# First stage: transfers by need, half 0 of the rows ahead of half 1, residual of x on GpSimd in pieces

## What was changed

The loads of the first stage are ordered x half 0, first weights (`wm` 0:2D), x half 1, then the small ones; the rest of `wm` is issued by ScalarE once x half 0 has landed. The layernorms run half 0 through both norms ahead of half 1 on DVE, ScalarE and GpSimd. TensorE transposes tile by tile as rows are normalised; the gate rows' product (`mod` 2) moves behind half 0's transposes and into a `T` bank; `first_proj(0)` moves ahead of half 1's transposes; the fillers are redistributed. The residual of x is made by GpSimd alone, in four pieces of two tiles, in the steps of pairs 1 to 4 (product at block 0, sum at block 8), and `w1`, `w2` are loaded in step 5 instead of step 1. The guard of the gates is computed from a copy in SBUF.

```diff
-BEFORE_MOD, BEFORE_H, BEFORE_C = 14, 24, 4
+BEFORE_MOD, BEFORE_REST, BEFORE_H, BEFORE_DOWN, BEFORE_C, BEFORE_PROJ, BEFORE_H1 = 22, 18, 4, 2, 6, 4, 6
...
+RESIDUAL_FROM = 1
...
 def m_order():
-    units = [("mod", 0, 0), ("mod", 0, 1), ("mod", 0, 2)]
+    units = [("mod", 0, 0), ("mod", 0, 1)]
     for half, first in ((0, range(1)), (1, range(1, 3))):
...
     for half in range(NHALF):
-        units += [("turn_h", k, half) for k in range(KD)]
+        units += [("turn_h", k, half) for k in range(KD)] + [("mod", 0, 2)] * (half == 0)
     units += [(what, 0, 3) for what in ("proj", "swap")]
...
 HALVES = [range(half * TPH, (half + 1) * TPH) for half in range(NHALF)]
-NORMS = [("x", 0), ("x", 1), ("h", 0), ("h", 1)] + [("x1", q) for q in range(QUARTERS)]
-NORM_TILES = HALVES + HALVES + [range(q * TPQ, (q + 1) * TPQ) for q in range(QUARTERS)]
+NORMS = [("x", 0), ("h", 0), ("x", 1), ("h", 1)] + [("x1", q) for q in range(QUARTERS)]
+NORM_TILES = [HALVES[0], HALVES[0], HALVES[1], HALVES[1]] + [range(q * TPQ, (q + 1) * TPQ) for q in range(QUARTERS)]
...
             sem(n) for n in ("normed_x", "centred", "modulated", "shifted", "normed_h", "normed"))
-        gated_h, base_done = [sem(f"gated_h{half}") for half in range(NHALF)], sem("base_done")
+        gates_done, gated_h, base_done = sem("gates_done"), sem("gated_h"), sem("base_done")
...
-            for half in range(NHALF):
+            def load_x(half):
                 sp.dma_start(xt[:, half * TPH:(half + 1) * TPH, :],
...
+            load_x(0)
+            sp.dma_start(wm[:, :, 0:2 * D], w_mod[:, :, 0:2 * D]).then_inc(wm_first_in, 16)
+            load_x(1)
             for dst, src in ((ident[:, :], ident_in), (ln_t[:, :], ln_cols), (wd[:, :, :, :], w_down)):
...
                     finish(p - 1)
-                if p == 1:
-                    sp.wait_ge(base_done, 2)
+                if p == RESIDUAL_FROM + QUARTERS:
+                    sp.wait_ge(base_done, QUARTERS)
                     sp.dma_start(w1_sb[:, :, :], w1).then_inc(w12_in, 16)
...
-            def turn_h(k, half):
-                bank = t_bank("turn_h", k, half)
-                pe.wait_ge(normed_h, (half + 1) * TPH)
+            def turn_h(half):
+                banks = [t_bank("turn_h", k, half) for k in range(KD)]
                 for c in range(TPH):
-                    mm = pe.transpose(bank[:, c * P:(c + 1) * P],
-                                      nbuf[:, TPH * half + c, k * P:(k + 1) * P], ident[:, :])
-                mm.then_inc(t_ready, 1)
+                    pe.wait_ge(normed_h, half * TPH + c + 1)
+                    for k in range(KD):
+                        mm = pe.transpose(banks[k][:, c * P:(c + 1) * P],
+                                          nbuf[:, TPH * half + c, k * P:(k + 1) * P], ident[:, :])
+                        if c == TPH - 1:
+                            mm.then_inc(t_ready, 1)
...
                 bank = m_bank("c", kind, half)
-                pe.wait_ge(t_used, T_AT["turn_h", KD - 1, half] + 1)
                 for k in range(KD):
+                    pe.wait_ge(t_used, T_AT["turn_h", k, half] + 1)
                     mm = pe.matmul(bank[:, :], wd[:, k, kind, :], hT[:, k, half * HALF:(half + 1) * HALF],
...
             mod_row(m_bank("mod", 0, 0), slice(0, 2 * D), 0).then_inc(m_ready, 1)
+            keep_clock(BEFORE_REST)
             pe.wait_ge(wm_rest_in, 16)
...
             mm.then_inc(m_ready, 1)
-            bank = m_bank("mod", 0, 2)
-            mod_row(bank, slice(0, D), 2 * D)
-            mod_row(bank, slice(D, 2 * D), 5 * D).then_inc(m_ready, 1)
...
             pe.wait_ge(low_in, 16 * LOW)
-            for half in range(NHALF):
-                for k in range(KD):
-                    turn_h(k, half)
-                if half == 0:
-                    keep_clock(BEFORE_C)
-                else:
-                    first_proj(0)
-                for kind in (1, 0):
-                    down(kind, half)
+            turn_h(0)
+            bank = t_bank("mod", 0, 2)
+            mod_row(bank, slice(0, D), 2 * D)
+            mod_row(bank, slice(D, 2 * D), 5 * D).then_inc(t_ready, 1)
+            keep_clock(BEFORE_DOWN)
+            for kind in (1, 0):
+                down(kind, 0)
+            keep_clock(BEFORE_C)
+            first_proj(0)
+            keep_clock(BEFORE_H1)
+            turn_h(1)
+            keep_clock(BEFORE_PROJ)
+            for kind in (1, 0):
+                down(kind, 1)
             for n in range(1, 4):
...
             act.dma_start(c_sb[:, :], c_cols).then_inc(c_in, 16)
-            act.dma_start(wm[:, :, 0:2 * D], w_mod[:, :, 0:2 * D]).then_inc(wm_first_in, 16)
-            act.dma_start(wm[:, :, 2 * D:6 * D], w_mod[:, :, 2 * D:6 * D]).then_inc(wm_rest_in, 16)
             act.wait_ge(c_in, 16)
             act.activation(e_c[:, :], c_sb[:, :], ACT.Exp, scale=-1.0).then_inc(exp_c, 1)
+            act.wait_ge(x_in[0], 16)
+            act.dma_start(wm[:, :, 2 * D:6 * D], w_mod[:, :, 2 * D:6 * D]).then_inc(wm_rest_in, 16)
...
-            for t in range(FIRST_H, NT):
-                act.wait_ge(shifted, NORMS.index(("x", t // TPH)) + 1)
-                act.activation(hbuf[:, t, :], xt[:, t, :], ACT.Identity, bias=shift[:, t:t + 1],
-                               scale=rstd[:, t:t + 1]).then_inc(normed_x, 1)
+            def normalised_x(half):
+                act.wait_ge(shifted, NORMS.index(("x", half)) + 1)
+                for t in HALVES[half][FIRST_H:]:
+                    act.activation(hbuf[:, t, :], xt[:, t, :], ACT.Identity, bias=shift[:, t:t + 1],
+                                   scale=rstd[:, t:t + 1]).then_inc(normed_x, 1)
+            normalised_x(0)
             normalised_h(0)
             take_turned(0)
+            normalised_x(1)
+            act.activation(mod_rows[:, 2:4, :], filled("mod", 0, 2)[:, :].rearrange("p (n d) -> p n d", d=D), ACT.Copy)\
+                .then_inc(t_used, 1)
+            take_c(0)
             normalised_h(1)
-            take_c(0)
             take_turned(1)
...
+            first_high(0)
             act.activation(rot[:, 1, HALF:S], filled("proj", 0, 3)[:, :], ACT.Copy).then_inc(t_used, 1)
...
-            first_high(0)
             first_high(1)
...
-            for norm in NORMS[:2]:
+            def residual(step):
+                piece = step - RESIDUAL_FROM
+                tiles = slice(TPQ * piece, TPQ * (piece + 1))
+                return xres[:, tiles, :], hbuf[:, tiles, :], xt[:, tiles, :]
+            def gate(step):
+                if step == RESIDUAL_FROM:
+                    pool.wait_ge(gates_done, 1)
+                base, h, _ = residual(step)
+                pool.tensor_tensor(base, h, mod_rows[:, 2:3, :].broadcast_to([P, TPQ, D]), ALU.mult).then_inc(gated_h, 1)
+            def add_x(step):
+                base, _, given = residual(step)
+                pool.wait_ge(gated_h, step - RESIDUAL_FROM + 1)
+                pool.tensor_tensor(base, base, given, ALU.add).then_inc(base_done, 1)
+            for norm in NORMS[:3]:
                 inverse_root(norm)
             split_pair(0)
-            for norm in NORMS[2:4]:
-                inverse_root(norm)
             pool.wait_ge(w_swap_in, 16)
...
-            tiles = slice(TPH, NT)
-            pool.wait_ge(m_used, M_AT["mod", 0, 2] + 1)
-            pool.tensor_tensor(xres[:, tiles, :], hbuf[:, tiles, :],
-                               mod_rows[:, 2:3, :].broadcast_to([P, TPH, D]), ALU.mult).then_inc(gated_h[1], 1)
-            pool.wait_ge(gated_h[1], 1)
-            pool.tensor_tensor(xres[:, tiles, :], xres[:, tiles, :], xt[:, tiles, :], ALU.add).then_inc(base_done, 1)
+            inverse_root(NORMS[3])
...
                         split_pair(p + 2)
+                    if 0 <= p - RESIDUAL_FROM < QUARTERS and i == 0:
+                        gate(p)
+                    if 0 <= p - RESIDUAL_FROM < QUARTERS and i == NT:
+                        add_x(p)
                     if p == NP - 1 and i in ROOT_AT:
...
-            def statistics(norm, src):
+            def statistics(norm, src, between=None):
...
                     dve.bn_stats(stats[:, t, :], src[:, t, :]).then_inc(stats_done, 1)
+                if between:
+                    between()
                 dve.wait_ge(stats_done, tiles_until(norm))
...
-            def modulate_first():
-                for t in range(FIRST_H):
+            def modulate(half):
+                first, rest = HALVES[half][:FIRST_H], HALVES[half][FIRST_H:]
+                for t in first:
                     dve.scalar_tensor_tensor(out=hbuf[:, t, :], in0=xt[:, t, :], scalar=mv[:, t, 0:1],
                                              in1=mod_rows[:, 1, :], op0=ALU.subtract, op1=ALU.mult).then_inc(centred, 1)
-                for t in range(FIRST_H):
+                for t in first:
                     dve.wait_ge(centred, t + 1)
...
-            def modulate(tiles, between=None):
-                n = len(tiles)
```

(73 more changed lines are left out.)

## The computation

```python
# per batch: x [1024, 256], c [256]; S=1024, D=256, 16 heads of 64, ranks 128, hidden 1024
sa, ca, ga, sb, cb, gb = (silu(c) @ wmod).reshape(6, 256)
ga = (2 * (ga >= 0) - 1) * max(|ga|, 0.25);  gb likewise
h = layernorm(x) * (1 + ca) + sa
# _L0_attn_ref(h):
n = layernorm(h) * ln_scale + ln_bias
c_q, c_kv = n @ w_down_q.T, n @ w_down_kv.T
q, k, v = c_q @ w_up_q.T, c_kv @ w_up_k.T, c_kv @ w_up_v.T      # per head
q, k = rope(q), rope(k)
o = softmax(q k^T / 8) v
x = x + ga * (o @ w_out.T + h)
h = layernorm(x) * (1 + cb) + sb
# _L0_ffn_ref(h): low-rank terms m1, m2 made of tokens 1 to 16 of h
f = gelu(h @ W1.T + scale * h @ m1^T + b1);  out = f @ W2.T + scale * f @ m2^T + b2
x = x + gb * out
```

## The kernel as it stood

| | before |
|---|---|
| time, median of 3 | 511.37 us |
| the profiled execution: its own time, span of its slowest core | 513.87 us, 512.1 us |
| spans of the cores | 500.7 to 512.1 us |
| busy: PE, PEld, DVE, ACT, POOL | 97%, 60%, 65%, 46%, 66% |
| 0 to 15 us of the span: PE, DVE, ACT, POOL busy; granted clock | 9.74, 5.53, 2.00, 3.89 us; 0.81 |
| 15 to 30 us | 14.70, 12.53, 6.46, 5.45 us; 0.74 |
| 30 to 45 us | 14.25, 13.21, 6.49, 12.21 us; 1.00 |
| 115 to 168 us (about pair 1) | 52.69, 39.50, 26.28, 42.33 us; 1.00 |
| 221 to 274 us (about pair 3) | 52.70, 40.07, 26.65, 45.14 us; 1.00 |

### Its profile

The page is one execution under the profiler, slowest core; times in us unless marked ns, Lnnn a source line. Parts: engine busy times, 40 slices in busy tenths (PEclk is TensorE's granted clock), DMA queues, the critical chain, the costliest instruction groups (busy, mean ns, idle before and its releaser), DMA issues.

```text
span 512.1 us, 7883 instructions; the slowest of 8 cores (500.7 to 512.1 us)
## 1 busy us (share of the span) xinstructions
PE 495.7 (97%) x2848; PEld 308.1 (60%) x2848; DVE 332.3 (65%) x597; ACT 237.8 (46%) x473; POOL 337.6 (66%) x273
## 2 busy tenths in 40 slices
PE   5999889999999999999999999999999999999997
PEld 5866455545544555555455555555544757899997
DVE  4788677568767776875777678587661129474432
ACT  1355534544554464454445545544545152743640
POOL 3269157796898798789788879977999655211100
PEclk8699989999999999999999999999999899788887
DMA  8500200001601200110120100011003000000001
GB/s 238 159 0 0 105 0 2 1 2 43 216 2 41 54 1 14 31 51 2 43 52 2 43 25 19 2 43 44 0 7 121 0 2 0 2 0 22 1 22 41
DMA packets 12550, 18.59 MB, mean 36 GB/s; under 512 B 5728, under 2 KB 9312, under 8 KB 12000
## 3 DMA queue, kind: packets, MB, share of 16 engines
q1 hardware_dynamic: 11568, 16.45, 10.5%
q10 hardware_dynamic: 944, 1.64, 1.0%
HBM read 12.66 MB, written 1.11 MB: 27 GB/s over the span
## 4 chain that ended last, share of the span: by engine, by line
PE 79%; DVE 6%; DMA 5%; ACT 3%; issue 3%; POOL 2%; ACTq 1%; POOLq 0%
PE O L710 19%; PE T L675 13%; PE M L441 10%; PE M L485 6%; PE M L533 5%; PE T L559 5%; PE T L680 5%; PE M L559 5%; DVE mxp L1144 4%; DMA mrows<-top 3%; DMA VS<-in_w_mod 2%; PE T L468 2%; ACT Pt L874 2%; POOL acc L1022 2%; PE T L500 1%
## 5 line engine op out<-in xcount | busy, mean ns | idle before, releaser
L1022 POOL TENSOR_TENSOR acc<-acc,Pt 128x512 f32<-128x512 f32 x192 | 243.8, 1291 | 50.1 <-ACT Pt L874 40.4
L1144 DVE TENSOR_REDUCE mxp<-M 128x1 f32<-128x512 f32 x256 | 162.2, 683 | 69.7 <-PE M L485 69.4
L874 ACT ACTIVATE Pt<-T 128x512 f32<-128x512 f32 x256 | 134.7, 600 | 107.2 <-PE T L680 106.2
L710 PE MATMUL O<-Pt,Vp 128*64 128x512 f32 x512 | 123.9, 605 | 0.0
L710 PEld LDWEIGHTS O<-Pt,Vp 128*64 128x64 f32 x512 | 31.1, 136 | 58.5 <-issue 46.2
L485 PE MATMUL M<-k_high,q_high 64*128 64x512 f32 x256 | 60.9, 443 | 1.5 <-DVE k_low L1137 1.4
L1022 POOL TENSOR_TENSOR acc<-Pt 128x512 f32<-128x512 f32 x32 | 47.1, 1495 | 17.3 <-ACT Pt L874 17.3
L485 PEld LDWEIGHTS M<-k_high,q_high 64*128 64x128 f32 x256 | 29.0, 184 | 45.5 <-DVE mxp L1144 20.3
L680 PE MATMUL T<-mrows,spread 64*128 64x512 f32 x256 | 53.0, 399 | 2.1 <-DMA mrows<-top 1.8
L675 PE MATMUL T<-q_high,k_high 64*128 64x512 f32 x256 | 54.6, 411 | 0.0
L675 PE MATMUL T<-q_high,k_low 64*128 64x512 f32 x256 | 52.3, 394 | 0.0
(11 more groups left out here) (172 smaller groups left out, 739.2 us busy)
## 6 DMA issues: line engine op xcount, KB each, us to landing
Vp<-VS SPq DMA_DIRECT2D x8, 512.0 KB, 2.9
rb<-inverse_sums SPq DMA_DIRECT2D x14, 256.0 KB, 4.0
w_sb<-in_w SPq DMA_DIRECT2D x2, 1024.0 KB, 7.1
xt<-in_x SPq DMA_DIRECT2D x2, 512.0 KB, 6.0
VS<-in_w_mod ACTq DMA_DIRECT2D x1, 1024.0 KB, 12.7
wp<-in_w_pair SPq DMA_DIRECT2D x8, 128.0 KB, 4.2
cos_sin<-in_rope SPq DMA_DIRECT2D x1, 1024.0 KB, 13.2
wo<-in_w_out SPq DMA_DIRECT2D x1, 1024.0 KB, 5.0
```

Source lines behind the costliest of these rows:

```text
L710: mm = pe.matmul(OB[DH * h:DH * h + DH, :], Vp[u][:, k, DH * h:DH * h + DH], Pt[:, (2 * i + h) % P_RING, :], start=(k == 0), stop=(k == NT ...
L874: act.activation(Pt[:, j % P_RING, :], bank[:, :], ACT.Exp, scale=SCALE).then_inc(t_used, 1)
L1022: added = pool.tensor_tensor(sl, Pt[:, (j - 2 + h) % P_RING, :] if k == 1 else sl, Pt[:, (j + h) % P_RING, :], ALU.add)
L1144: dve.tensor_reduce(mxp[:, part, at, m % 2:m % 2 + 1], filled("max", p, n, h)[:, :], AX.X, ALU.max)\
```

## On the chip

The edit saved 0.51% of the run time.

The changed kernel took 508.81 us (median of 7 runs) against 511.37 (median of 7); the ratio is 0.9949, 95% interval [0.9927, 0.9971], so 1.5 to 3.7 us were won.

A forecast was written before the change was run, and what follows sets the result against it. The prediction took TensorE (busy 97%) to bound the kernel, though it mostly waits in the first stage. 511.4 - 1.8 (first stage) - 0.3 (less contention) + 0.3 (pieces) = 509.6 us, range 506.3 to 513.0.

The forecast's parts named there:

- Modulation rows near 11.5, half 0's second scale near 20: First stage: with x half 0 and first weights ahead in one queue, half 0's second scale comes 3.5 us earlier.
- Half 1's scale near 29.4, transposes near 33, products near 38.2, 1.8 us won: First stage: scale no earlier, transposes following the tiles, no residuals between splits of c; 1.8 us won, give or take 1.
- 40.06: First stage before the change: time in us when TensorE could begin the head-pair products needing all rows.
- 0.3 us for less contention: Term of the sum: 0.3 us taken off for less DVE and GpSimd contention.
- About 0.3 us of the pieces should surface: Pairs 1 to 4: of some 12 us of residual pieces on GpSimd, about 0.3 us in all lengthens the time.
- The feared 1 us in each of four pairs: Pairs 1 to 4: most of a residual piece surfaces in every pair because GpSimd already holds up the loop, 1 us each.
- The way to the other side, 514 us: Pieces surface 1 us per pair, first stage wins only 1 us: 514 us; slower by over 0.3% had chance 0.23.

The follow-up runs named there:

- 0.9928: Changed kernel with the old transfers: both halves of x first on SyncE's queue, both parts of the modulation weights at once on ScalarE's; 507.19 us, ratio 0.9928 [0.9891, 0.9964].

## Looking back

### Why the prediction was right, and which of its steps were wrong

The prediction said 509.6 us, as 511.4 less 1.8 for an earlier first stage, less 0.3 for less contention, plus 0.3 for the pieces; the time was 508.81. Time and direction came out, the terms did not: that the sum came within 1 us is luck.

The main cause of the gain is that the residual of x left the first stage. With that alone done to the kernel before, the ratio was 0.9925 [0.9890, 0.9960]; the whole change gave 0.9949 [0.9927, 0.9971], no more than that within the intervals. With the residual put back into the first stage of the changed kernel the ratio was 0.9999 [0.9950, 1.0048]. There it stands closer to the products on half 1 than it did before, and the stage ended 1.7 us later on the median core than before the change, so this second run confirms what the residual can cost there, and doesn't show that the order of halves and the transfers by need bring nothing.

- **"Modulation rows near 11.5, half 0's second scale near 20": right.** Measured 11.4 and 18.6 on core 1; half 0's normalised rows began at 18.1 to 19.8 on all eight cores.
- **"Half 1's scale near 29.4, transposes near 33, products near 38.2, 1.8 us won": this is the step that failed.** Measured on the slowest core: scale 36.15, transposes from 38.59, products at 44.04. The median core's products started at 41.74 against 42.55, 0.8 us earlier. The estimate had no term for the second part of the modulation weights. But its transfer is now issued only after x half 0 has landed (7.64 us on core 1), takes 14 us, and its sixteen narrow products, first needed in the tail, stand ahead of half 0's transposes on TensorE and, by their copy, ahead of half 1 on DVE. They started at 16.8 to 21.7 us by core, against 14.7 to 17.8 before. With that transfer issued at once, the latest core's products started at 41.17 instead of 44.04.
- **The base was read from an odd core.** 40.06, from which the 1.8 was counted, was the earliest of eight cores (up to 43.31). That core was the slowest for another reason, a granted clock of 0.80 in the tail. The list of all cores' stages, not the page of the slowest, is the base of such a sum.
- **"0.3 us for less contention": the mis-sized term.** On two of the eight cores of the kernel before, DVE's product and sum of the residual (128x1024 each) took 2.57 to 2.65 and 3.28 us beside GpSimd, against 1.21 and 2.18 on the core that the prediction was read from. TensorE then waited, and its products on half 1 ran at 0.63 us instead of 0.40, so that from their start to the transfer of the first maxima rows, which closes the stage, these cores took 22.3 to 22.4 us and the others 20.3 to 20.4. That transfer started at 65.6 there and at 60.4 to 63.4 on the others. With the residual alone taken out, the median core's came no earlier (63.25 against 62.97), the latest 1.6 us earlier. The time is that of the slowest core. Over the executions that enter the ratios its span fell from 509.1 to 505.6 us (medians) with the residual alone taken out, while the median core's stayed (503.3 and 503.9). That the late cores of the stage are the ones that set the time is inferred: in the profiled execution they took 440.3 and 438.7 us behind it and ended at 505.9 and 504.3. A late core with both stretches of low clock would end near 65.6 + 442.8 = 508.4 us, where the slowest core of the other executions did (508.6 to 509.3, once 512.2). The Trainium skill says in "SBUF — State Buffer", "Who interferes with whom", that a DVE instruction with two SBUF inputs and a GpSimd instruction that reads SBUF can't run together, and that the later one blocks until the first is done. The traces agree: a DVE operation of 0.42 us, started 0.1 us behind GpSimd's of 2.35, took 2.53.
- **"About 0.3 us of the pieces should surface": none was seen to.** Their eight operations took 1.275 us each, 10.2 in all; GpSimd's idle time before its sums was 7 us less, and cores of equal clock took as long behind the stage as before (438.8, 440.1 or 442.8 us). The feared 1 us in each of four pairs did not come.
- **The way to the other side, 514 us**, needed pieces that surface and a first stage that wins only 1 us. The stage of the median core did win no more than that (62.48 against 62.97); the pieces did not surface, and the latest cores won more (64.66 against 65.64).

Left open: each kernel's stages are seen in one execution only. The latest stage ended 1.6 us earlier with the residual alone taken out, the slowest core's span fell by 3.5: how the rest comes about isn't shown. How often a core joins a late stage with both stretches of low clock (near 70 and near 400 us, 4 us together) was not counted, and it is part of every median: with the sixteen narrow products moved behind half 0's transposes, the stage was 1.3 us longer and the ratio still 0.9919. Whether the order of halves costs or gives anything beside the residual's move isn't decided; 0.9925, 0.9928 and 0.9949 have overlapping intervals. A kernel that has the second weights at once and no late fillers was not tried.

### What to carry to other kernels

Work that nobody needs yet belongs in a later gap of an engine, and above all not beside a DVE operation with two SBUF inputs that the next engine waits for: the residual cost nothing measurable in the pairs, and put back into the first stage, behind the gates, it made that 2 us longer on the median core and 4 on the latest. When the metric is the slowest of eight cores, look at the stage's end on every core; a change can win by taking away the latest class and leave the median where it was. And ask of a transfer made "by need" which in-order queue has its first reader: a product for the tail stood ahead of half of the rows.

### What the runs showed of the hardware

- A DVE sum of 128x1024 f32 from two SBUF tiles took 3.28 us where GpSimd's operation had 2.2 us left to run, and 2.18 where it had 1.1; a product of that size took 1.22 us where DVE began 0.05 us first, and then GpSimd's took 3.39 (2.35 for one of that size that began first).
- The same load of x half 0 (512 KB) let its first reader start at 5.0 us on some cores and up to 7.9 on others of one execution, with nothing else ahead of it in its queue. The 1 MB of second weights took 12 to 14 us on all eight.
- In one execution of one kernel, TensorE's granted clock was 0.85, 0.93 or 1.00 in 62 to 85 us and 0.91 or 1.00 in 390 to 410 us, by core. With 1.00 in both a core took 438.8 us behind the first stage, with 0.85 and 0.91 it took 442.8.
